# Causal masks placed side by side on TensorE, and an input tile transposed right behind the query rows

## The chip, the core and the metric

The kernel runs on one core of a Trainium2 chip. The metric is the time of one launch on the device in microseconds (us), lower is better; of several runs the median counts. The engines are named as in the profile: PE (TensorE, the matmuls), PEld (its weight loads, which can overlap matmuls), DVE (VectorE), ACT (ScalarE), POOL (GpSimd), SP (SyncE, which starts most DMAs).

## What is computed

`x` has 8 batches of 512 rows and 512 columns. Per batch, cut from the reference:

```python
xn = _layernorm(x)
q, k, v = xn @ Wq, xn @ Wk, xn @ Wv          # 8 query heads, 2 key/value heads, 64 columns each
q, k = _apply_rope(q, cos, sin), _apply_rope(k, cos, sin)
scores = where(causal, q @ k.T * DH**-0.5, NEG)
out = softmax(scores) @ v
geo = where(causal, qp[:, None] * kp[None, :], NEG)   # qp, kp: first 3 columns of a head on a direction
geo_out = softmax(geo) @ v
s = (out + head_scales * (geo_out - out)) @ Wo
logits = clip(xn @ gate_w.T, -50, 50); top_w, top_idx = top_k(logits, 2); rw = softmax(top_w)
f = xn @ W.T + (a sparse update of W per expert, weighted by rw, for the two experts of a row)
return x + s * silu(f)
```

## The kernel before, in words

**Stages.** Up to about 111 us the weights and the first batch are prepared; then come 64 heads (8 batches x 8 heads, to about 741 us); then the rows are gathered by expert, multiplied with their expert's matrix, and the outputs are put together (to 1109 us). The change touches the heads and, once, the first head.

**How heads are staged.** Every engine runs its own written-out list of instructions in order, and semaphores join them. The lists are made of steps, one for each head g (0 to 63) and six before g = 0. In step g PE and ACT and DVE work on three heads: the scores of head g+1 (and the first product of g+2), the weights of head g, the values of head g-1. The work of the next batch is dealt out over the steps by `g mod 8` (called the remainder in the prediction): tile t of 128 rows of `x` is normalised (`R_NORM`), transposed and projected on the query columns (`R_XT`, odd steps up to 49, 28 tiles in all), projected on the rest (`R_PB`, even steps), rotated (`rotate`, `R_ROPE`, odd steps) and split in a high and a low part on ACT and POOL (`leading`, `low`). The columns of a finished batch are transposed in remainder 4 (`geo_rows`: TK, TQ), 5 and 6 (`k_rows`: the high parts `kh` and low parts `kl` of keys), and the counts of the routing in remainder 1 (`route`).

**Scores of a head.** A head's 512 x 512 scores are made in row blocks i = 3, 2, 1, 0 of 128 rows, each with P*(i+1) columns. Six groups go to three PSUM banks: s3, s2, s01 (query by key, two matmuls each, L799 and L800) and g3, g2, g01 (the rank-one scores, one matmul, L814). Each block gets its causal mask by one more matmul, identity times a triangle of -1e30, both bf16, over the last 128 columns (L801, L816). s01 and g01 hold two blocks. DVE takes the row maxima (NM, L1382) when `sc_full` is counted up, ACT the exponentials (L1112, L1123), DVE joins both (`combine`, L1401), PE transposes the result (`weight_rows`, to cb), ACT copies it (CTS, L1131), and PE multiplies by V (`values`, L838).

**The work banks.** All other transposes and the projections use two PSUM banks, `work[0]` and `work[1]`, in turn. The list `USES` says in which order, for the whole program: use number u has bank u mod 2, and waits until use u-2 has been emptied. `_step_uses` makes a step's part of the list, and must name the uses in the order in which PE makes them.

**A tile's way.** PE transposes it (`transpose_x`, four matmuls XN), ACT copies the bank to XTH (`x_columns`, L1060, the FP32R part), DVE subtracts to XTL (`low_x`, L1306) and so empties the bank, PE projects (`project_q`, 12 matmuls, L730 to L732). In ACT's step `take_q` or `take_rest` (which empties the bank `pb`, with LG last) stands directly behind the first CTS.

**POOL** in an odd step: one head's rows (KG, L619) after `combine` of the step, the inverse deviation (L602), the low parts of keys (L591) and queries (L596), then indirect DMAs.

Of the kernel before, what the change touches and what calls it, by code (L numbers as in the profile page):

```python
# [64 lines left out]
def _step_uses(g):  # L65
    uses = []
    if 0 <= g < NG - 2:
        uses += [("qt", g + 2)]
    for v, r in ((0, R_K0), (1, R_K1)):
        n = batch_at(g, r)  # L70
        if n is not None:
            uses += [("kh", n, v), ("kl", n, v)]
    n = batch_at(g, R_GEO)
    if n is not None:
        uses += [("tk", n), ("tq", n)]
    if route_at(g) is not None:
        uses += [("route", route_at(g))]
    t = tile_at(g, R_XT)
    if t is not None:
        uses += [("xt", t), ("pa", t)]  # L80
    t = tile_at(g, R_PB)
    if t is not None:
        uses += [("pb", t)]
    n = batch_at(g, R_MAX)
    if n is not None:
        uses += [("mm", n)]
    return uses
# [16 lines left out]
def build(nc, x, Wq, Wk, Wv, Wo, head_scales, gate_w, ffn_W, atoms, expert_atom_weights, importance,  # L104
# [11 lines left out]
    with ExitStack() as ctx:  # L116
# [594 lines left out]
        def _(pe):  # L711
# [74 lines left out]
            def scores(g, group):  # L786
# [8 lines left out]
                bank = SG[BANK[group]]  # L795
                for i, at_ in {"s3": ((3, 0),), "s2": ((2, 0),), "s01": ((1, 0), (0, 2 * P))}[group]:
                    end = at_ + P * (i + 1)
                    q = QT[g % 2][:, i * P:(i + 1) * P]
                    pe.matmul(bank[:, at_:end], q, K1[:, v, 0:end - at_], start=True, stop=False)  # L799
                    pe.matmul(bank[:, at_:end], q, K2[:, v, 0:end - at_], start=False, stop=False)  # L800
                    last = pe.matmul(bank[:, end - P:end], identb[:], maskN[:], start=False, stop=True)  # L801
                last.then_inc(sc_full, 1)

            def rank_one(g, group):
# [6 lines left out]
                bank = SG[BANK[group]]  # L811
                for i, at_ in {"g3": ((3, 0),), "g2": ((2, 0),), "g01": ((1, 0), (0, 2 * P))}[group]:
                    end = at_ + P * (i + 1)
                    pe.matmul(bank[:, at_:end], QG[n % 2][:, i * P:(i + 1) * P], KG[g % 3][:, 0:end - at_],  # L814
                              start=True, stop=False)
                    last = pe.matmul(bank[:, end - P:end], identb[:], maskN[:], start=False, stop=True)  # L816
                last.then_inc(gs_full, 1)

# [47 lines left out]
            def step(g):  # L866
# [4 lines left out]
                if ahead:  # L871
                    scores(g + 1, "s2")
                    rank_one(g + 1, "g3")
                if behind:
                    values(g - 1, 2)
# [4 lines left out]
                if 0 <= g < NG - 2:  # L880
                    q_rows(g + 2)
                if behind:
                    values(g - 1, 1)
# [12 lines left out]
                if route_at(g) is not None:  # L896
                    route_counts(route_at(g))
                t = tile_at(g, R_XT)
                if t is not None:
                    transpose_x(t)  # L900
                if ahead:
# [3 lines left out]
                if -1 <= g < NG - 2:  # L905
                    scores(g + 2, "s3")
                if t is not None:
                    project_q(t)
# [73 lines left out]
            scores(0, "s2")  # L982
            rank_one(0, "g3")
            scores(0, "s01")
            rank_one(0, "g2")
# [69 lines left out]
        def _(act):  # L1055
# [85 lines left out]
            def step(g):  # L1141
# [17 lines left out]
                if 0 <= g < NG - 2:  # L1159
                    rows(("qt", g + 2), QT[g % 2][:], P)  # L1160
                if ahead:
                    exp_rank_one(g + 1, 2)
# [7 lines left out]
                if n is not None:  # L1170
                    geo_copies(n)
                t = tile_at(g, R_XT)
                if t is not None:
                    x_columns(t)
                if ahead:
# [630 lines left out]
```

## Time and profile before

| | |
|---|---|
| runs | 1110.18, 1110.21, 1111.19 us; median 1110.21 |
| profiled execution | 1111.02 us; its span 1109.3 us, mean granted clock 0.968 |
| busy in the span | PE 1001.7 us (90%), PEld 842.2 (76%), DVE 723.6 (65%), ACT 605.3 (55%), POOL 458.4 (41%) |
| heads, 111 to 640 us | PE 487.9 of 529 us, DVE 381.3, ACT 401.4, POOL 249.2; granted clock 1.00 |

The profile is one execution. A timeline row gives the start in us from the span's start, the duration in us, the engine, the line, the operation, output<-inputs with shapes, and in brackets how long the engine stood idle before it and for whom. "x4" is four instructions of one kind taken together. Ends of matmuls are modelled: matmuls overlap their successors, so the distance between starts says more than the durations. Busy time is an average over stages with different limits.

### The profile page before, as it was taken

To read this page: it belongs to the slowest core of one execution; us is meant where nothing else is said; L and a number is where in the kernel's file an instruction comes from. 1 tells how busy PE (TensorE), PEld (TensorE's weight loads), DVE (VectorE), ACT (ScalarE), POOL (GpSimd) and SP (SyncE) were. 2 spreads that over 40 slices of the span, in tenths; PEclk is the share of its full clock that TensorE was granted. 3 is DMA by queue.
4 is the path that set the end of the run, shared out by engine and by line. 5 is a ranking of instruction groups with operands and counts; after the bars stand their busy time and mean duration, and the time that the engine had idled before them with its cause. 6 is when DMAs were issued, how large, how long until landed. Compare 5 with 4: busy or idle time off the path is not lost.

```text
span 1109.3 us, 19565 instructions
## 1 busy us (share of the span) xinstructions
PE 1001.7 (90%) x6584; PEld 842.2 (76%) x6584; DVE 723.6 (65%) x1689; ACT 605.3 (55%) x1732; POOL 458.4 (41%) x411
## 2 busy tenths in 40 slices
PE   2868998998998989998998989888999999999997
PEld 2756787887877877887877878776888888877775
DVE  3594776776776776776776677749444444445777
ACT  2134787787776776776776778756111211113332
POOL 3051244244356455456456243434322223206764
PEclk9787999999999999999999999978999999999999
DMA  8201131231211211121210102347554544449997
GB/s 244 91 1 58 66 107 57 106 105 58 70 49 22 58 43 22 50 50 22 53 47 13 30 20 101 149 148 245 171 161 156 160 159 161 159 147 321 382 394 258
DMA packets 66463, 130.72 MB, mean 118 GB/s; under 512 B 14175, under 2 KB 23583, under 8 KB 65657
## 3 DMA queue, kind: packets, MB, share of 16 engines
q1 hardware_dynamic: 48608, 93.41, 24.0%
q0 software_dynamic: 17760, 36.07, 11.5%
q8 instruction: 57, 0.93, 0.4%
q14 instruction: 38, 0.30, 0.1%
HBM read 76.40 MB, written 53.04 MB: 117 GB/s over the span
## 4 chain that ended last, share of the span: by engine, by line
PE 55%; DVE 16%; ACT 14%; DMA 8%; issue 4%; POOL 1%; SPq 0%; DVEq 0%; POOLq 0%; ACTq 0%
PE O L838 7%; PE sg L1023 5%; PE sg L1024 4%; PE sg L1022 4%; ACT PT L1112 4%; PE work L713 4%; PE cb L713 4%; PE work L730 4%; PE sg L799 3%; PE work L732 3%; PE work L731 3%; DVE NM L1382 3%; DMA FA<-ao_d 3%; ACT GT L1123 2%; PE sg L800 2%
## 5 line engine op out<-in xcount | busy, mean ns | idle before, releaser
L619 POOL TENSOR_SCALAR KG<-KRX,onehot 24x512 fp32r<-24x512 f32 x64 | 100.2, 1565 | 305.2 <-DVE PT L1401 296.2
L1112 ACT ACTIVATE PT<-sg,NM 128x512 f32<-128x512 f32 (+3 forms) x256 | 135.2, 539 | 130.7 <-DVE NM L1382 130.7
L838 PE MATMUL O<-V,CTS 128*128 128x64 f32 x1280 | 173.0, 276 | 0.0
L838 PEld LDWEIGHTS O<-V,CTS 128*128 128x128 f32 x1280 | 165.8, 198 | 2.4
L694 POOL DMA_INDIRECT XG<-xn_d,TLI x71 | 73.5, 1036 | 168.1 <-PE work L713 84.2
L1382 DVE TENSOR_REDUCE NM<-sg 128x1 f32<-128x512 f32 (+3 forms) x256 | 116.3, 475 | 36.9 <-PE sg L801 35.4
L1123 ACT ACTIVATE GT<-sg,NMG 128x512 f32<-128x512 f32 (+3 forms) x256 | 137.3, 550 | 2.6 <-PE sg L816 2.6
L1401 DVE SCALAR_TENSOR_TENSOR PT<-GT,RR,PT 128x512 f32<-128x512 f32 (+3 forms) x256 | 134.3, 546 | 2.3
L1131 ACT ACTIVATE CTS<-cb 128x384 f32<-128x384 f32 (+1 forms) x192 | 105.7, 550 | 16.9 <-PE cb L713 16.7
L799 PE MATMUL sg<-K,QT 128*128 128x512 f32 (+3 forms) x256 | 102.2, 400 | 8.7 <-ACT PT L1112 6.4
L730 PE MATMUL work<-WXH,XTH 128*128 128x512 f32 (+1 forms) x256 | 95.8, 374 | 15.8 <-DVE XTL L1306 15.8
L713 PE MATMUL cb<-ident,PT 128*128 128x128 f32 x640 | 104.8, 280 | 0.0
L1022 PE MATMUL sg<-DPH,XGTH 128*128 x216 | 91.2, 422 | 5.5 <-DVE DPL L1722 3.1
L705 POOL DMA_INDIRECT FY<-y_d,posi x64 | 69.2, 1081 | 60.5 <-DMA y_d<-YG 28.0
L814 PE MATMUL sg<-KG,QG 72*128 72x512 f32 (+3 forms) x256 | 93.6, 395 | 0.1
L1718 DVE TENSOR_SCALAR YG<-sg,GL 128x512 f32<-128x512 f32 x54 | 40.5, 751 | 78.6 <-PE sg L1024 76.5
L1023 PE MATMUL sg<-DPL,XGTH 128*128 x216 | 90.9, 421 | 0.0
L732 PE MATMUL work<-WXH,XTL 128*128 128x512 f32 (+1 forms) x256 | 90.0, 351 | 0.0
L731 PE MATMUL work<-WXL,XTH 128*128 128x512 f32 (+1 forms) x256 | 89.9, 351 | 0.0
L1024 PE MATMUL sg<-DPH,XGTL 128*128 x216 | 87.4, 405 | 0.0
L800 PE MATMUL sg<-K,QT 128*128 128x512 f32 (+3 forms) x256 | 83.3, 326 | 0.0
L1306 DVE TENSOR_TENSOR XTL<-work,XTH 128x512 fp32r<-128x512 f32 x32 | 22.1, 692 | 93.6 <-ACT XTH L1060 93.5
(247 smaller groups left out, 2451.4 us busy)
## 6 DMA issues: line engine op xcount, KB each, us to landing
y_d<-YG SPq DMA_DIRECT2D x71, 256.0 KB, 2.0
xn_d<-XN SPq DMA_DIRECT2D x32, 256.0 KB, 2.0
upd_d<-DP SPq DMA_DIRECT2D x16, 512.0 KB, 2.7
DP<-upd_d SPq DMA_DIRECT2D x4, 2048.0 KB, 10.4
FX<-in_L_attn_x SPq DMA_DIRECT2D x32, 256.0 KB, 8.7
out<-FO SPq DMA_DIRECT2D x32, 256.0 KB, 7.6
X<-in_L_attn_x SPq DMA_DIRECT2D x28, 256.0 KB, 2.7
ao_d<-DP SPq DMA_DIRECT2D x14, 512.0 KB, 3.6
```

What stands on the lines that cost most here:

```text
L713: return pe.transpose(dst, src, ident[0:rows, 0:rows])
L730: pe.matmul(dst, XTH[i][:, c, :], WXH[:, c, cols], start=c == 0, stop=False)
L732: last = pe.matmul(dst, XTL[i][:, c, :], WXH[:, c, cols], start=False, stop=c == NC - 1)
L799: pe.matmul(bank[:, at_:end], q, K1[:, v, 0:end - at_], start=True, stop=False)
L838: last = pe.matmul(O[:, i, :], CTS[:, g % 2, o:o + P], V[:, n % 3, j, h // REP, :], start=j == 0, stop=j == i)
L1022: pe.matmul(dst, XGTH[k][:, c, :], hi, start=c == 0, stop=False)
L1023: pe.matmul(dst, XGTH[k][:, c, :], lo, start=False, stop=False)
L1024: last = pe.matmul(dst, XGTL[k][:, c, :], hi, start=False, stop=c == NC - 1)
L1112: act.activation(PT[g % 2][:, OFF[i]:OFF[i] + w], SG[bank][:, at_:at_ + w], ACT.Exp, bias=NM[:, g % 2, i:i + 1], accum_out=LS[:, g % 2, 0, ...
L1123: act.activation(GT[:, g % 2, OFF[i]:OFF[i] + w], SG[bank][:, at_:at_ + w], ACT.Exp, bias=NMG[:, n % 2, i, h:h + 1], accum_out=LS[:, g % 2 ...
L1382: dve.tensor_reduce(NM[:, g % 2, i:i + 1], SG[bank][:, at_:at_ + P * (i + 1)], axis=AX, op=ALU.max, negate=True).then_inc(nm_made, 1)
L1401: dve.scalar_tensor_tensor(PT[g % 2][:, cols], GT[:, g % 2, cols], RR[:, g % 2, i:i + 1], PT[g % 2][:, cols], ALU.mult, ALU.add).then_inc( ...
```

## The change

Two things are changed. First, the masks: in s01 and g01 the mask of block 1 is followed directly by the mask of block 0, which now opens its accumulation, and block 0's products come behind it. The mask of s2 moves behind the product of g3, in front of g3's own mask (`middle_masks`). s3 and g2 keep their order. No matmul is added or taken away. Second, `transpose_x` on PE moves from behind the key, geo and route transposes to directly behind the query rows, `x_columns` on ACT to directly behind their copy, and `("xt", t)` in the list of banks to directly behind `("qt", g + 2)`. `low_x` on DVE keeps its place.

```diff
@@ _step_uses
     if 0 <= g < NG - 2:
         uses += [("qt", g + 2)]
+    t = tile_at(g, R_XT)
+    if t is not None:
+        uses += [("xt", t)]
...
     t = tile_at(g, R_XT)
     if t is not None:
-        uses += [("xt", t), ("pa", t)]
+        uses += [("pa", t)]
@@ scores (rank_one alike, with one matmul)
-                for i, at_ in {"s3": ((3, 0),), "s2": ((2, 0),), "s01": ((1, 0), (0, 2 * P))}[group]:
+
+                def products(i, at_, first):
                     end = at_ + P * (i + 1)
                     q = QT[g % 2][:, i * P:(i + 1) * P]
-                    pe.matmul(bank[:, at_:end], q, K1[:, v, 0:end - at_], start=True, stop=False)
-                    pe.matmul(bank[:, at_:end], q, K2[:, v, 0:end - at_], start=False, stop=False)
-                    last = pe.matmul(bank[:, end - P:end], identb[:], maskN[:], start=False, stop=True)
-                last.then_inc(sc_full, 1)
+                    pe.matmul(bank[:, at_:end], q, K1[:, v, 0:end - at_], start=first, stop=False)
+                    return pe.matmul(bank[:, at_:end], q, K2[:, v, 0:end - at_], start=False, stop=not first)
+
+                if group != "s01":
+                    products({"s3": 3, "s2": 2}[group], 0, True)
+                    if group == "s3":
+                        mask(group, 3, 0, False).then_inc(sc_full, 1)
+                else:
+                    products(1, 0, True)
+                    mask(group, 1, 0, False)
+                    mask(group, 0, 2 * P, True)
+                    products(0, 2 * P, False).then_inc(sc_full, 1)
+
+            def mask(group, i, at_, first):
+
+                end = at_ + P * (i + 1)
+                return pe.matmul(SG[BANK[group]][:, end - P:end], identb[:], maskN[:], start=first, stop=not first)
+
+            def middle_masks():
+
+                mask("s2", 2, 0, False).then_inc(sc_full, 1)
+                mask("g3", 3, 0, False).then_inc(gs_full, 1)
@@ step on PE
                     scores(g + 1, "s2")
                     rank_one(g + 1, "g3")
+                    middle_masks()
...
                     q_rows(g + 2)
+                t = tile_at(g, R_XT)
+                if t is not None:
+                    transpose_x(t)
                 if behind:
                     values(g - 1, 1)
                     values(g - 1, 0)
...
-                t = tile_at(g, R_XT)
-                if t is not None:
-                    transpose_x(t)
                 if ahead:
                     rank_one(g + 1, "g01")
@@ step on ACT
                     rows(("qt", g + 2), QT[g % 2][:], P)
+                t = tile_at(g, R_XT)
+                if t is not None:
+                    x_columns(t)
                 if ahead:
                     exp_rank_one(g + 1, 2)
...
-                t = tile_at(g, R_XT)
-                if t is not None:
-                    x_columns(t)
```

PE in step 5 (remainder 5), from the query rows (first row) to g01, before. DP holds the columns of queries and keys, XN the tile, cb the transposed weights, sg the scores; the digit behind a name is the buffer:

```order
L713 MATMUL work0<-ident,DP 128x128 [waits work_free0]
L713 MATMUL work0<-ident,DP 128x128 x3
L838 MATMUL O<-V,CTS 128x64 [waits ct_made]
...
L713 MATMUL cb0<-ident,PT1 128x128 x2
L713 MATMUL work1<-ident,DP 128x128 [waits work_free1,khi_made]
L713 MATMUL work1<-ident,DP 128x128 x3
L713 MATMUL work0<-ident,DP 128x128 [waits work_free0,klo_made]
L713 MATMUL work0<-ident,DP 128x128 x3
L713 MATMUL work1<-ident,XN1 128x128 [waits work_free1,xn_made]
L713 MATMUL work1<-ident,XN1 128x128 x3
L814 MATMUL sg2<-KG0,QG0 128x256 [waits l_made]
```

The same place after:

```order
L716 MATMUL work0<-ident,DP 128x128 [waits work_free0]
L716 MATMUL work0<-ident,DP 128x128 x3
L716 MATMUL work1<-ident,XN1 128x128 [waits work_free1,xn_made]
L716 MATMUL work1<-ident,XN1 128x128 x3
L869 MATMUL O<-V,CTS 128x64 [waits ct_made]
...
L716 MATMUL work0<-ident,DP 128x128 [waits work_free0,khi_made]
L716 MATMUL work0<-ident,DP 128x128 x3
L716 MATMUL work1<-ident,DP 128x128 [waits work_free1,klo_made]
L716 MATMUL work1<-ident,DP 128x128 x3
L837 MATMUL sg2<-KG0,QG0 128x256 [waits l_made]
```

The tile's transposes are now the second use of a work bank in the step; the high and low parts of the keys have exchanged banks.

ACT in the same step, before, from the rest of the tile before (`take_rest`, which empties work1):

```order
L1076 ACTIVATE QR0<-work1 128x128 [waits work_full1]
L1077 ACTIVATE V<-work1 128x128
L1078 ACTIVATE LG<-work1 128x8
...
L1096 ACTIVATE QT1<-work0 128x512 [waits work_full0]
L1123 ACTIVATE GT,LS<-sg1,NMG 128x384 [waits gs_full]
L1131 ACTIVATE CTS<-cb0 128x384 [waits ct_full]
L1096 ACTIVATE K1<-work1 128x512 [waits work_full1]
L1096 ACTIVATE K2<-work0 128x512 [waits work_full0]
L1060 ACTIVATE XTH1<-work1 128x512 [waits work_full1]
```

And after:

```order
L1110 ACTIVATE QR0<-work1 128x128 [waits work_full1]
L1111 ACTIVATE V<-work1 128x128
L1112 ACTIVATE LG<-work1 128x8
...
L1130 ACTIVATE QT1<-work0 128x512 [waits work_full0]
L1094 ACTIVATE XTH1<-work1 128x512 [waits work_full1]
L1157 ACTIVATE GT,LS<-sg1,NMG 128x384 [waits gs_full]
L1165 ACTIVATE CTS<-cb0 128x384 [waits ct_full]
L1130 ACTIVATE K1<-work0 128x512 [waits work_full0]
L1130 ACTIVATE K2<-work1 128x512 [waits work_full1]
```

XTH has moved ahead of an exponential (g2), a copy of weights and the two key copies.

PE in step 5, the products and masks of s2 and g3, before:

```order
L799 MATMUL sg1<-K1,QT0 128x384 [waits l_made]
L800 MATMUL sg1<-K2,QT0 128x384
L801 MATMUL sg1<-maskN,identb 128x128
L814 MATMUL sg2<-KG0,QG0 128x512 [waits l_made,kg_made]
L816 MATMUL sg2<-maskN,identb 128x128
```

And after:

```order
L803 MATMUL sg1<-K1,QT0 128x384 [waits l_made]
L804 MATMUL sg1<-K2,QT0 128x384
L837 MATMUL sg2<-KG0,QG0 128x512 [waits l_made,kg_made]
L819 MATMUL sg1<-maskN,identb 128x128
L819 MATMUL sg2<-maskN,identb 128x128
```

s2's mask, whose end lets DVE start on s2, stands one product later, and with it behind that product's waits.

## Rows read from the trace of the kernel before

**Rows 1.** The page's chain that ended last, shares of the span by engine.
```profile
PE 55%; DVE 16%; ACT 14%; DMA 8%; issue 4%; POOL 1%; SPq 0%; DVEq 0%; POOLq 0%; ACTq 0%
```

**Rows 2.** The page's costliest groups: busy, mean | idle before, releaser.
```profile
L730 PE MATMUL work<-WXH,XTH 128*128 128x512 f32 (+1 forms) x256 | 95.8, 374 | 15.8 <-DVE XTL L1306 15.8
...
L1306 DVE TENSOR_TENSOR XTL<-work,XTH 128x512 fp32r<-128x512 f32 x32 | 22.1, 692 | 93.6 <-ACT XTH L1060 93.5
```

**Rows 3.** Timeline of step 27, ACT and PE: start us, us, engine.
```profile
392.07 0.60 ACT L1131 ACTIVATE CTS<-cb 128x512 f32<-128x512 f32 x1 [0.20 <-PE cb L713]
...
392.31 0.78 PE L838 MATMUL O<-V,CTS 128*128 128x64 f32 x6
...
393.72 0.63 ACT L1096 ACTIVATE QT<-work 128x512 fp32r<-128x512 f32 x1
...
396.56 0.51 PE L730 MATMUL work<-WXH,XTH 128*128 128x512 f32 x1 [1.15 <-DVE XTL L1306]
```

**Rows 4.** Timeline of PE in step 37.
```profile
500.54 0.66 PE L713 MATMUL work<-ident,DP 128*128 128x128 f32 x4 [1.82 <-POOL DP L591]
501.03 0.60 PE L713 MATMUL work<-ident,XN 128*128 128x128 f32 x4
501.39 0.36 PE L814 MATMUL sg<-KG,QG 72*128 72x256 f32 x1
...
502.66 0.23 PE L801 MATMUL sg<-maskN,identb 128*128 128x128 bf16 x1
503.10 0.50 PE L730 MATMUL work<-WXH,XTH 128*128 128x512 f32 x1 [0.21 <-DVE XTL L1306]
```

**Rows 5.** Timeline of ACT and PE in step 39.
```profile
519.70 0.59 ACT L1131 ACTIVATE CTS<-cb 128x512 f32<-128x512 f32 x1
...
520.75 0.66 PE L713 MATMUL work<-ident,DP 128*128 128x128 f32 x4 [1.21 <-ACT LG L1078]
...
524.68 0.50 PE L730 MATMUL work<-WXH,XTH 128*128 128x512 f32 x1 [0.33 <-DVE XTL L1306]
```

**Rows 6.** Timeline of POOL and DVE at the end of step 27.
```profile
395.89 1.27 POOL L596 TENSOR_TENSOR DP<-DP 128x512 f32<-128x512 f32 x1
...
396.82 1.02 DVE L1324 TENSOR_TENSOR rt<-QR,rope 128x640 f32<-128x640 f32 x1
...
399.42 0.20 DVE L1388 RECIPROCAL RL<-LS 128x8 f32<-128x8 f32 x1
```

**Rows 7.** Timeline of DVE and POOL in step 51, and all runs of line 1325 (ns min/median/max).
```profile
643.97 2.45 DVE L1325 TENSOR_TENSOR rt<-QR,rope 128x320 f32<-128x320 f32 x1
...
644.80 1.27 POOL L596 TENSOR_TENSOR DP<-DP 128x512 f32<-128x512 f32 x1
...
L1325 DVE TENSOR_TENSOR rt<-QR,rope x32: 478/484/2446, 43.3 to 644.0; 128x320 f32<-128x320 f32 x32
```

**Rows 8.** Timeline of PE in step 28.
```profile
405.84 0.61 PE L713 MATMUL work<-ident,TQ 128*24 128x128 f32 x4 [0.62 <-ACT QT L1096]
```

**Rows 9.** Timeline of PE in step 28, products and masks of s2 and g3.
```profile
400.55 0.34 PE L800 MATMUL sg<-K,QT 128*128 128x384 f32 x1
400.73 0.23 PE L801 MATMUL sg<-maskN,identb 128*128 128x128 bf16 x1
400.77 0.48 PE L814 MATMUL sg<-KG,QG 72*128 72x512 f32 x1
401.09 0.23 PE L816 MATMUL sg<-maskN,identb 128*128 128x128 bf16 x1
```

**Rows 10.** Timeline of weight loads in step 26 and of DVE in step 33.
```profile
386.26 0.19 PEld L799 LDWEIGHTS sg<-K,QT 128*128 128x128 f32 x1 [0.30 <-ACT QT L1096]
...
454.57 0.56 DVE L1382 TENSOR_REDUCE NM<-sg 128x1 f32<-128x384 f32 x1 [0.27 <-PE sg L801]
```

**Rows 11.** Timeline of DVE in step 58.
```profile
694.64 0.20 DVE L1388 RECIPROCAL RL<-LS 128x8 f32<-128x8 f32 x1 [1.47 <-ACT GT L1123]
```

**Rows 12.** 413 to 421 us: PE, PEld, DVE, ACT, POOL busy, then granted clock, DMA, GB/s.
```profile
413.00:421.00 8.00, 6.18 (x37) 5.20 (x37) 2.47 (x6) 5.91 (x20) 6.69 (x6) 0.79 0.07 4
```

More of the change, by code:

```diff
@@ L811, in rank_one, with products @@
                 bank = SG[BANK[group]]
-                for i, at_ in {"g3": ((3, 0),), "g2": ((2, 0),), "g01": ((1, 0), (0, 2 * P))}[group]:
+                def products(i, at_, first):
                     end = at_ + P * (i + 1)
[L814 to L817, printed above, removed]
+                    return pe.matmul(bank[:, at_:end], QG[n % 2][:, i * P:(i + 1) * P], KG[g % 3][:, 0:end - at_],
+                                     start=first, stop=not first)
+                if group != "g01":
+                    products({"g3": 3, "g2": 2}[group], 0, True)
+                    if group == "g2":
+                        mask(group, 2, 0, False).then_inc(gs_full, 1)
+                else:
+                    products(1, 0, True)
+                    mask(group, 1, 0, False)
+                    mask(group, 0, 2 * P, True)
+                    products(0, 2 * P, False).then_inc(gs_full, 1)
             def weight_rows(g, k):
@@ L983, in _ @@
             rank_one(0, "g3")
+            middle_masks()
             scores(0, "s01")
@@ L1160, in step @@
                     rows(("qt", g + 2), QT[g % 2][:], P)
+                t = tile_at(g, R_XT)
+                if t is not None:
+                    x_columns(t)
                 if ahead:
```

## The prediction, made before the changed kernel ran

> **What bounds the kernel now.** I read the page's chain first: PE carries 55% of what ended last, DVE 16% and ACT 14% [rows 1], so a microsecond taken off PE is worth at most one, and in places nothing. Then the costliest groups: before the projection's first matmul (L730) PE stands idle 15.8 us for DVE's low part of the input tile (XTL, L1306), and DVE stands 93.6 us for ACT's copy XTH [rows 2]. These are what the move of the tile could touch. Then I read the timeline step by step. The batches repeat, so g mod 8 ("remainder") names a step. Only odd steps hold a transpose of an input tile: 7 of remainder 1 with heads under way, 6 each of 3, 5 and 7; the three before g = 0 have no query rows, and nothing passes anything there.
>
> **The listed idle time is too short.** It is counted from a modelled end. In step 37 the mask stands at 502.66, a matmul behind a mask starts 0.04 later [rows 9], and the projection starts at 503.10 [rows 4]: 0.40 us lost, listed as 0.21. I add 0.19 to each.
>
> **The tile's transposes move: a new wait.** The work banks alternate. Behind the query rows, the tile gets the bank that the step before last used for `pb`, which ACT empties in `take_rest`, directly behind CTS (weights k = 0). Step 39 shows how long that takes, since its query rows wait for the same thing today: CTS starts at 519.70 and PE goes on at 520.75, 1.05 us later [rows 5]. In step 27 CTS starts at 392.07, so the transposes can start at 393.12; PE is through with the query rows at 392.31 [rows 3]. So in remainders 1, 3 and 5 PE stands for 393.12 - 392.31 = 0.81 us, and values 1 and 0, g2, weight rows 1 and all behind them are queued behind it. In remainder 7 the wait is there already, at the query rows, and none is added.
>
> **What it gives back, by kind of step.**
> - Remainder 3: the projection waits 1.15 + 0.19 = 1.34 [rows 3]. ACT's copy XTH now comes right behind QT: 393.72 + 0.63 + 0.63 = 395.0 at the latest, and XTL (0.69) by 395.7, before PE arrives at 396.56 - 1.34 + 0.81 = 396.03. So 1.34 goes and 0.81 comes: 0.53 for PE.
> - Remainder 7: 0.33 + 0.19 = 0.52 goes [rows 5], nothing comes: 0.52.
> - Remainder 5: PE stands in both orders until POOL has the low part of the keys, at 500.54 [rows 4]. Today the tile's transposes (0.36, from 501.03 to 501.39) come after that wait and the projection waits 0.40 more. After, the transposes and their 0.81 lie before 500.54, where 1.82 was idle: 0.36 + 0.40 = 0.76.
> - Remainder 1: the projection's wait and an earlier one for QT go, 0.81 and the late count rows of the routing come; I reckon 0.1 at PE.
>
> **What is late next.** DVE's `rotate` follows XTL. It does not start earlier for being ready earlier: its tensor_tensor reads two operands in SBUF, and so does POOL's L596. In step 27, L1324 starts at 396.82, before POOL's end at 395.89 + 1.27 = 397.16, and takes 1.02 [rows 6]. In step 51, which has no tile, `rotate` comes early already, and L1325, 0.48 in the median, takes 2.45 us, until 0.35 past POOL's end at 644.80 + 1.27 = 646.07 [rows 7]. In step 27 after the change L1324 would be issued at about 395.8 and end where it ends now. POOL's chain hangs on `combine` of the same step, which nothing makes earlier. So DVE opens step 28 at 399.42 as now [rows 6], and from there it runs without a gap to NM, exp, QT and the wait of PE at 405.84 [rows 8]. PE's 0.53 turns into a longer wait there: remainder 3 gives 0, remainder 1 likewise 0. In remainder 5 the same bound (POOL's end about 1.27 behind 500.54, plus 399.42 - 397.16 = 2.26 from it to the next head) gives 504.1, where PE, today at its projection from 503.10, still has the most of it before it: 0.76 stays. In remainder 7 POOL ends later against the projection, and the bound leaves a part of the 0.52; I take 0.45, between 0.3 and 0.52.
> The Trainium skill, "SBUF — State Buffer", section on the shared port pair, says that a Vector instruction with two SBUF inputs and a GpSimd instruction that reads SBUF exclude each other, and the second waits for the whole of the first. By that rule, the trace agrees: 2.45 us against a median of 0.48. Without it remainder 3 would keep up to 0.53 more, six times, 3.2 us.
>
> **The masks.** 63 heads; three pairs per head come together. A mask itself is cheap, but the matmul behind it shows the load of its weights: from L800 to the second mask of s2 and g3 it takes 401.09 - 400.55 = 0.54 [rows 9]. After, g3's load hides behind L800: 0.18 (L800) + 0.18 x 512 / 384 = 0.24 (g3 without the load) + about 0.055 from mask to mask (128 / 384 of 0.18 = 0.06, less a little) = 0.475, so 0.065 less. The trace shows no mask behind a mask; the bounds are 0.04 (a mask to the next start) and 0.12 (that 0.04 and the load that g3 shows, 0.32 - 0.24 = 0.08) [rows 9], so 0.08 gained to nothing. In s01 and g01 the matmul behind is 128 wide, and loads bound both orders: 0 to 0.02 each. Together 0.02 to 0.12 per head, 0.09 taken, 5.7 us if PE alone set the end.
> It doesn't. Against it stands a delay: s2 is announced only after g3's product, 0.24 us later. DVE waits for it where PE leads: NM in step 33 stands 0.27 for it [rows 10], then exp s2, exp g3 and CTS follow on ACT; CTS has 0.20 slack [rows 3], so it comes 0.04 later than now and not 0.065 earlier. On CTS hangs QT, and on QT the s3 product of the steps of remainder 0 and 2 (a wait of 0.30 in step 26 [rows 10]), the keys of remainder 6, the stall in 1, 3 and 5. In the last heads without tiles the loop is ACT's, and DVE stands 1.47 for it [rows 11]. I take +0.04 for remainder 5 to 6, -0.05 from s01 in remainder 5, and 0 elsewhere: the masks give nothing. Bounds: 5.7 gained, or 50 x 0.24 = 12 lost if there were no slack anywhere.
>
> **Sum.** Six batches x (0.76 + 0.45 - 0.02) = 7.1 us. The profiled execution took 1111.02 us (span 1109.3 and 1.7 around it), 0.8 above the median of 1110.21. One reason may lie at 413 to 421 us, where the granted clock was 0.79, partly the lower level of 1.2 GHz, around the 1.8 us wait [rows 12]; the other batches don't show it. I expect no more of it, since the idle time in that step falls into two pieces; that is in the median already. The experts' stage starts from the last head and shifts with it. 1111.0 - 7.1 = 1103.9; from the median 1103.1. I take 1103.
>
> **Rivals.**
> - *PE is the bound throughout.* For it: 55% of the chain. Then all that PE is given counts: 6 x (0.53 + 0.76 + 0.52 + 0.10) = 11.5, and the masks' 5.7, together 17: 1094, and some 7 less if the new stall is half as long (19 steps x 0.4). Against it: DVE's chain in remainder 4. 1087 to 1098. Chance 0.15.
> - *Slower: the late announcement of s2.* One mechanism: s2's mask behind g3 delays NM, exp s2, exp g3, CTS, and with it QT, the bank that the tile's transposes wait for, and s3. Price 0.24 for each of 50 steps = 12, less 7: +5, 1115. It decides when more than 7.1 / 50 = 0.14 us per step gets through, that is when the slack before CTS is under 0.1 rather than 0.20. For it: DVE waits for s2 in remainders 1 and 5 already. Chance 0.15.
> - *The gains are swallowed.* The tile is ready earlier, but PE stands for the bank what it stood for XTL, and remainder 5 finds another wait behind POOL's (K2's copy, the bank that XTL must empty). Within 2 us of now: 1108 to 1112. Chance 0.10.
> - *Forecast*, 0.60: own range 1099 to 1107.
>
> **Chances.** Under 0.2% (2.2 us) a measurement of this kernel tells nothing from no change. Faster: 0.60 + 0.15 = 0.75, and 0.01 of the third case. Same: 0.09. Slower: 0.15. The range 1096 to 1109 leaves out half of the first rival and the slower one, 0.2.
>
> **What would show it.** In the profile after: the transposes XN of remainders 1, 3 and 5 with a wait for ACT LG of about 0.6 listed; no wait left at L730 in steps with heads; DVE's wait for XTH well under today's 93.6 in all; `rotate` (L1324) stretched to 2 us in remainder 3; PE's wait at TQ in remainder 4 grown from 0.62 to over 1; g3 following L800 after 0.18, the two masks 0.05 apart; NM on s2 waiting more. Eight heads 1.2 us shorter in the middle of the heads. I am wrong if XN starts without a wait, if `rotate` isn't stretched, or if CTS starts later than 1.0 us behind the query rows.

## The result, and the profile after

The changed kernel took 1093.66 us in the median (1090.76 to 1097.93, 4 runs), the kernel before 1110.7 beside it: ratio 0.9835 [0.9803, 0.9867]. Measured again later, 6 runs against 17, it took 1099.27, ratio 0.9869 [0.9832, 0.9905], 14.5 us of 1110. The direction was as forecast. The size was not: 7 us were forecast, the two measurements gave 17.0 and 14.5, and 1093.66 lies below the range of 1096 to 1109.

The page's chain of the kernel after, shares of the span by engine, beside [rows 1], and its costliest groups, beside [rows 2] (busy, mean ns | idle before, releaser):

```profile
PE 50%; DVE 17%; ACT 14%; DMA 10%; issue 5%; POOL 2%; SPq 0%; DVEq 0%; POOLq 0%; ACTq 0%
```
```profile
L733 PE MATMUL work<-WXH,XTH 128*128 128x512 f32 (+1 forms) x256 | 94.2, 368 | 4.7 <-DVE XTL L1340 4.7
```
```profile
L1340 DVE TENSOR_TENSOR XTL<-work,XTH 128x512 fp32r<-128x512 f32 x32 | 22.0, 689 | 50.1 <-ACT XTH L1094 50.1
```

The projection's wait fell from 15.8 to 4.7 us, all of which lies ahead of head 0, and DVE's wait for XTH from 93.6 to 50.1. PE's share of the chain fell by 5 points.

Step 27 of the kernel after, PE and ACT, beside [rows 3] (start us, us, engine):

```profile
382.90 0.62 PE L716 MATMUL cb<-ident,PT 128*128 128x128 f32 x4
383.36 0.60 PE L716 MATMUL work<-ident,DP 128*128 128x128 f32 x4
384.71 0.63 PE L716 MATMUL work<-ident,XN 128*128 128x128 f32 x4 [0.75 <-ACT LG L1112]
```
```profile
383.56 0.60 ACT L1165 ACTIVATE CTS<-cb 128x512 f32<-128x512 f32 x1
...
384.37 0.20 ACT L1112 ACTIVATE LG<-work 128x8 f32<-128x8 f32 x1
...
385.21 0.64 ACT L1130 ACTIVATE QT<-work 128x512 fp32r<-128x512 f32 x1
385.69 0.65 ACT L1094 ACTIVATE XTH<-work 128x512 fp32r<-128x512 f32 x1
```

The tile's transposes wait for the bank that LG empties, 0.75 listed, 1.15 behind the start of CTS (forecast 1.05). The same wait, 0.75, stands in all 19 steps of remainders 1, 3 and 5. The copy XTH comes directly behind QT, and the projection follows without a gap.

DVE and POOL at the end of that step, beside [rows 6], and PE's wait for the bank of TQ one step on, beside [rows 8]:

```profile
387.37 1.97 DVE L1358 TENSOR_TENSOR rt<-QR,rope 128x640 f32<-128x640 f32 x1
```
```profile
387.37 1.28 POOL L599 TENSOR_TENSOR DP<-DP 128x512 f32<-128x512 f32 x1
```
```profile
397.34 0.61 PE L716 MATMUL work<-ident,TQ 128*24 128x128 f32 x4 [0.98 <-ACT QT L1130]
```

`rotate` is stretched from 1.02 to 1.97 us beside POOL's subtraction, and PE stands 0.98 at TQ where it stood 0.62.

The masks of s2 and g3 in that step of the kernel after, beside [rows 9]:

```profile
381.05 0.33 PE L804 MATMUL sg<-K,QT 128*128 128x384 f32 x1
381.23 0.39 PE L837 MATMUL sg<-KG,QG 72*128 72x512 f32 x1
381.46 0.29 PE L819 MATMUL sg<-maskN,identb 128*128 128x128 bf16 x2
381.58 0.83 PE L869 MATMUL O<-V,CTS 128*128 128x64 f32 x6
```

The row of the kernel before that follows its second mask [rows 9]:

```profile
401.16 0.83 PE L838 MATMUL O<-V,CTS 128*128 128x64 f32 x6
```

g3 follows after 0.18, and the two masks take 0.12 from the first's start to the values. From the second product of s2 to the values it is 0.53, where it was 0.61 (400.55 to 401.16).

**A ruler for the rest.** Whole runs are blunt: head 0 begins between 108.5 and 114.6 us in the traces whichever kernel it is, and twelve runs of the kernel before went from 1104.7 to 1116.5. I therefore measure in each trace from the reciprocal RL, which DVE makes once per head, to that of the next head; from head 17 on the steps repeat from batch to batch within 0.1, most within 0.05. Medians over heads 9 to 56, named by the head at which the interval ends (mod 8), in us:

| Kernel | 0 | 1 | 2 | 3 | 4 | 5 | 6 | 7 | eight heads |
|---|---|---|---|---|---|---|---|---|---|
| before | 11.03 | 8.04 | 11.45 | 8.08 | 11.19 | 9.28 | 13.13 | 10.57 | 82.76 |
| masks alone | 11.04 | 7.97 | 11.37 | 8.00 | 11.13 | 9.51 | 13.05 | 10.51 | 82.58 |
| tile alone | 10.65 | 7.91 | 11.45 | 8.12 | 11.17 | 9.28 | 11.73 | 11.14 | 81.46 |
| after | 10.57 | 7.90 | 11.36 | 8.03 | 11.15 | 9.27 | 11.65 | 11.04 | 80.97 |

### The profile page after: what moved, and what is told of

It is laid out like the page before. It is cut to its first block, busy times and chain, and to the rows that moved or that the text cites. A ratio compares the mean times of both kernels' runs of the same rounds, so it can differ in the third digit from the quotient of the medians.

```text
span 1092.3 us, 19565 instructions
## 1 busy us (share of the span) xinstructions
PE 992.1 (91%) x6584; PEld 839.8 (77%) x6584; DVE 735.9 (67%) x1689; ACT 603.4 (55%) x1732; POOL 460.5 (42%) x411
## 4 chain that ended last, share of the span: by engine, by line
PE 50%; DVE 17%; ACT 14%; DMA 10%; issue 5%; POOL 2%; SPq 0%; DVEq 0%; POOLq 0%; ACTq 0%
DMA out<-FO 6%; PE O L869 5%; ACT PT L1146 5%; PE sg L1057 5%; PE sg L1058 4%; PE sg L1056 4%; PE work L716 4%; DVE NM L1416 4%; PE work L733 3%; PE cb L716 3%; PE work L735 3%; PE work L734 3%; ACT GT L1157 3%; PE sg L803 3%; DVE PT L1435 2%
## 5 line engine op out<-in xcount | busy, mean ns | idle before, releaser
L803 PE MATMUL sg<-K,QT 128*128 128x512 f32 (+3 forms) x256 | 101.6, 397 | 9.4 <-ACT PT L1146 7.4
L716 PE MATMUL cb<-ident,PT 128*128 128x128 f32 x640 | 107.1, 283 | 0.0
L819 PE MATMUL sg<-maskN,identb 128*128 128x128 bf16 x512 | 84.9, 227 | 0.0
L1278 ACT ACTIVATE XGTH<-work 128x512 fp32r<-128x512 f32 x52 | 30.6, 593 | 96.2 <-PE work L716 96.2
```

Source lines behind the costliest of these rows:

```text
L716: return pe.transpose(dst, src, ident[0:rows, 0:rows])
```

## The experiments

Diffs are against the changed kernel where nothing else is said. The first four kernels take the change apart.

**e1_before_again** is the kernel before, unchanged.

> The kernel before, unchanged, as a control. In the two profiles the changed kernel is 17.0 us shorter in its span, but only 11.0 of it lies between the reciprocal of head 0 and that of head 63 (624.0 us before, 613.1 after); 3.2 lie ahead of the first head and 2.8 behind the last, where no instruction but the masks of head 0 changed places. Theory A (the heads' order is all that the change touches; the rest is how DMAs happened to land in one execution): the times agree with before, ratio 1.000 within 0.003, and its profile has 624 us between the two reciprocals, while its first reciprocal (112.4 in the one profile) and its end can lie several us off. Theory B (the 6 us outside belong to the change): first reciprocal at 112 and the last stage 373 us long again, each within 0.5.

Measured: 1109.9 (12 runs), ratio 1.0 [0.9972, 1.0029]. So 0.3% is what one comparison can tell here. Eight heads: 82.77. Theory B fails: head 0's reciprocal stands at 110.46 and the span ends 370.5 behind head 63's, so the 6 us by which the first two profiles differ outside the heads don't belong to the change. The 624 of theory A did not come back either: it is 630.3, with two longer stretches of eight heads and 60.84 in the last seven intervals (see "The clock").

**e2_masks_only** leaves the tile in its old place (ACT's `x_columns` and the list of banks likewise).

```
                     q_rows(g + 2)
-                t = tile_at(g, R_XT)
-                if t is not None:
-                    transpose_x(t)
...
                     route_counts(route_at(g))
+                t = tile_at(g, R_XT)
+                if t is not None:
+                    transpose_x(t)
```

> The masks moved as in the change, the tile where it was. The forecast gave the masks 0, with bounds from 5.7 gained to 12 lost. Theory A (s2 announced 0.24 us later uses up the 0.20 before CTS; nothing is gained in most steps): 1108.5 to 1111, heads 623 to 625 us. Theory B (PE is the bound wherever the trace shows it busy, so most of 0.09 us per head counts): 1104 to 1107, heads 618 to 621. Theory C (the steps in which the changed kernel is 0.05 to 0.15 shorter, remainders 0 to 4, are the masks', and a part of remainder 5 and 6): heads about 3 us shorter, 1107.5.

Measured: 1111.4, ratio 1.0007 [0.9978, 1.0036]. The table shows more than the median: six intervals are 0.06 to 0.08 shorter, and the one to head 5 is 0.23 longer. The late announcement shows in DVE's waits for PE between heads 8 and 56: those of NM on s2 grow from 3.5 to 13.8 us in all, while those of NM on s01 fall from 22.2 to 10.9. PE and DVE in step 28, where the interval begins:

```profile
408.46 0.61 PE L713 MATMUL work<-ident,TQ 128*24 128x128 f32 x4 [0.92 <-ACT QT L1127]
```
```profile
401.83 0.19 DVE L1419 RECIPROCAL RL<-LS 128x8 f32<-128x8 f32 x1
...
403.61 0.56 DVE L1413 TENSOR_REDUCE NM<-sg 128x1 f32<-128x384 f32 x1
```

NM on s2 starts 1.78 behind the reciprocal. In the kernel before it starts 1.59 behind (401.01 and 399.42). In the tile-only kernel, whose products of s2 start nearly half a microsecond earlier against the reciprocal (0.41 behind it, 0.87 before), it starts 1.58 behind:

```profile
397.83 0.20 DVE L1418 RECIPROCAL RL<-LS 128x8 f32<-128x8 f32 x1
...
399.41 0.55 DVE L1412 TENSOR_REDUCE NM<-sg 128x1 f32<-128x384 f32 x1
```

The late announcement of s2 costs 0.2 there, and it comes out as a longer wait of PE at TQ (0.62 to 0.92).

**e3_tile_only** moves the tile and leaves the masks (`rank_one` is edited like `scores`).

```
-                    if group == "s3":
-                        mask(group, 3, 0, False).then_inc(sc_full, 1)
+                    mask(group, {"s3": 3, "s2": 2}[group], 0, False).then_inc(sc_full, 1)
...
-                    mask(group, 0, 2 * P, True)
-                    products(0, 2 * P, False).then_inc(sc_full, 1)
+                    products(0, 2 * P, True)
+                    mask(group, 0, 2 * P, False).then_inc(sc_full, 1)
...
-                middle_masks()
```

> The tile's transposes and copy moved as in the change, the masks in their old order. The forecast: 7.1 us less, from remainders 5 (0.76 per batch) and 7 (0.45), 0 from 1 and 3. Theory A: heads 616.9 us, time 1103; per batch -0.75 over the two heads after remainder 5 and -0.45 after 7. Theory B (PE the bound): 1.8 us per batch, heads 612.5, time 1099. In both PE waits for ACT's LG at the tile's transposes in 19 steps, some 0.6 to 0.75 listed.

Measured: 1101.81, ratio 0.9917 [0.9887, 0.9946]. Intervals 6 and 7 together lose 0.83, 0 and 1 together 0.51, 2 to 5 nothing: 1.30 per eight heads.

**e4_pairs_only** has the tile and the masks of s2 and g3 in their old places and puts only the masks of s01 and of g01 side by side (e2's edit, and e3's first and last).

> Only the masks of s01 and g01 stand side by side; s2 and g3 keep their own masks behind their products, the tile stays. Theory A (the matmul behind such a mask is 128 wide, weight loads bound both orders): 0 to 0.02 us per group, at most 2.5 us in all and less on the path: 1109 to 1110.5, and from the first mask to the transposes behind s01 about 0.37 us, as now. Theory B (each mask taken out from between two FP32R matmuls saves a whole hidden load, 0.08): two groups x 63 x 0.08 = 10 us: 1100.

Measured: 1113.54, ratio 1.0022 [0.9997, 1.0047]; eight heads 82.78. The pairs do nothing.

**e6_after_again** is the changed kernel once more, and **e7_tile_middle** has e3's middle edit alone: the change without the pairs.

> The changed kernel, unchanged, on the chip of this call. By the traces of the first six kernels the middle of the heads (head 8 to head 56) takes 80.97 us per eight heads here, 82.77 before: 6 x 1.80 = 10.8 less. Theory S (steady gain only): 1110.2 - 10.8 - 1.0 for the first eight heads = 1098.4. Theory C (clock): each of the four traces with the tile in its old place also holds one to three stretches of about 1.2 us at a lower granted clock in the heads, the two with the moved tile none; that makes about 2.4 more, 1096. Rival (the first measurement is simply right): 1093 to 1094, ratio 0.9835. Head to head 63 without the last seven steps: 556.3 under both S and C.

> The tile moved and the middle masks (s2, g3) side by side, the pairs of s01 and g01 as before. Theory: the pairs give nothing (the pairs alone moved no interval by more than 0.02), all the masks' gain is the middle pair's: eight heads take 80.97 to 81.05 us, as with the whole change, the waits the same. Rival: with PE as the bound everywhere, the pairs are worth 0.02 each after all, 0.3 us per eight heads: 81.3, half way back to the tile alone (81.46).

Measured: 1099.27, ratio 0.9869 [0.9832, 0.9905], and 1099.23, ratio 0.9866 [0.9825, 0.9907]; eight heads 80.99 and 81.01. All that the masks give is the middle pair's. Both times lie above the 1096 and 1098.4 that e6's theories expected.

**The clock.** In nine of twelve traces without an added filler at head 61 the last seven intervals took 59.6 to 60.9 us, in three 55.9 to 56.7. The windows between the reciprocals of heads 60, 61 and 62, of the changed kernel measured again and of its first profile (columns: us, then busy of PE, PEld, DVE, ACT, POOL, granted clock, DMA share, GB/s):

```profile
699.08:707.91 8.83, 7.21 (x34) 6.63 (x34) 4.41 (x12) 6.08 (x20) 6.47 (x6) 0.57 0.05 3
707.91:720.05 12.14, 12.14 (x66) 10.79 (x65) 6.93 (x17) 6.59 (x21) 3.43 (x2) 0.61 0.26 89
```
```profile
696.20:704.67 8.47, 6.86 (x38) 6.25 (x38) 4.40 (x13) 5.91 (x20) 6.46 (x6) 0.60 0.06 3
704.67:712.13 7.46, 7.46 (x64) 6.75 (x63) 6.81 (x17) 6.37 (x21) 1.71 (x2) 1.00 0.43 35
```

A granted clock of 0.6 means mostly the lower level of 1.2 GHz. It falls where PE has just stood 2.67 to 2.94 us for head 61's exponentials, and how long it stays there differs from run to run: in slices of 1 us, 6.8 us in the first profile of the changed kernel and 17.1 in the later one. In the time of one and the same kernel that is 4 to 5 us (56.74 and 60.68 here, 55.87 and 60.84 for the kernel before). In the middle of the heads the same happens in small: stretches of eight heads about 1.2 us longer stand once to three times in each of the four traces that have the tile in its old place and no filler (nine in all), each begun in the interval that holds PE's 1.82 us wait (to head 6) or in the one directly behind it [rows 4, 12]. That wait stands 24 times in these traces, so most of the time nothing follows it. No such stretch stands between heads 0 and 48 of the other traces.

A third wait, of 2.1 to 2.2 us ahead of head 53, stands in nearly all the kernels. These are the windows from the reciprocal of head 52 to that of head 53, in the tile-only kernel, the kernel before and the changed kernel measured again (same columns):

```profile
640.90:650.70 9.80, 8.18 (x47) 7.44 (x48) 7.19 (x27) 7.14 (x22) 4.49 (x4) 0.65 0.17 54
```
```profile
647.60:656.66 9.06, 7.44 (x52) 6.74 (x52) 7.10 (x27) 6.80 (x22) 3.75 (x4) 0.81 0.18 58
```
```profile
635.16:644.21 9.05, 6.29 (x52) 5.40 (x52) 7.09 (x26) 6.69 (x22) 3.75 (x4) 1.00 0.17 58
```

At 0.81 the interval is no longer than at 1.00; at 0.65 it is 0.74 longer, and with the masks alone, also at 0.65, it takes 9.89. So the traces of e2 and e3 carry 0.7 to 0.8 us there that the table's medians don't show. Two kernels fill the first two waits.

**e8_before_filled**, an edit of the kernel before:

```
+                if v == 0 and n > 0:
+                    work_wait(pe, work_free, ("kl", n, v))
+                    for i in range(22):
+                        pe.matmul(wbank(("kl", n, v))[:, 0:P], identb[:], maskN[:], start=True, stop=True)
                 pe.wait_ge(klo_made, n * NI + NI)
```

> The kernel before, with 22 more matmuls (128 columns bf16, 1.2 us, results overwritten) ahead of PE's wait for the low part of the keys in the steps of remainder 5, where PE stood 1.82 us. They change no wait's end. Theory C: the wait of 1.82 is what lowers the granted clock now and then; filled, the seven stretches of eight heads all take 82.7 to 82.8 and none 83.6 to 84.3; median 1 to 3 us under the kernel before, 1108. Rival: the dips come from other waits, or at random: one to three such stretches as before, median within 0.1%. Second rival: the fillers overrun the wait: up to 0.2 per step, 1 us slower.

Measured: 1107.66, ratio 0.9961 [0.9931, 0.9992]. PE around a filled wait:

```profile
411.39 1.40 PE L754 MATMUL work<-maskN,identb 128*128 128x128 bf16 x22 [0.26 <-ACT QT L1100]
412.96 0.66 PE L713 MATMUL work<-ident,DP 128*128 128x128 f32 x4 [0.16 <-POOL DP L591]
```

Eight heads take 82.80, none of the stretches is left, and a kernel that does 22 matmuls more per batch is faster, if only by 4.3 us with an interval from 0.9 to 7.7. By the traces the stretches were nine in four executions, at 1.2 us each 2.7 per execution.

**e9_after_filled**, the changed kernel:

```
+                if g == 60:
+                    work_wait(pe, work_free, ("qt", g + 2))
+                    for i in range(40):
+                        pe.matmul(wbank(("qt", g + 2))[:, 0:P], identb[:], maskN[:], start=True, stop=True)
                 if ahead:
                     scores(g + 1, "s01")
```

> The changed kernel, with 40 more matmuls of the same kind (2.2 us) ahead of PE's wait of 2.67 us for the exponentials of head 61. Traces so far: after that wait the granted clock was 0.52 to 0.60 for one step and 0.62 to 0.64 for the next in four of six (last seven intervals 60.8 us), 0.78 and 1.00 or 0.60 and 1.00 in two (55.9, 56.7). Theory C: filled, the clock stays up, the last seven intervals take 55 to 56 us each time, and the median is 2 to 4 us under the changed kernel's of this call, with a smaller spread. Rival: the clock falls for what lies in a longer stretch around it, and nothing changes.

Measured: 1094.79, ratio 0.9823 [0.9783, 0.9863], 4.5 under the changed kernel measured beside it. The filler and the same two windows:

```profile
699.24 2.40 PE L911 MATMUL work<-maskN,identb 128*128 128x128 bf16 x40
702.34 0.39 PE L803 MATMUL sg<-K,QT 128*128 128x256 f32 x1 [0.70 <-ACT PT L1150]
```
```profile
700.73:707.80 7.07, 6.37 (x61) 5.50 (x59) 4.29 (x13) 5.68 (x20) 5.59 (x6) 1.00 0.06 3
707.80:715.31 7.51, 6.95 (x57) 5.95 (x56) 6.85 (x17) 6.38 (x21) 2.59 (x3) 1.00 0.41 44
```

The clock stays at 1.00, and the last seven intervals take 55.47.

**e13_before_both_fills** is the kernel before with both fillers.

> The kernel before with both fillers: 22 matmuls ahead of the wait for the low part of the keys in remainder 5, and 40 ahead of the wait for the exponentials of head 61. Theory C: eight heads at 82.7 to 82.8 throughout and the last seven intervals 55.5 instead of 60.8: 1107.7 - 5 = 1102.5 to 1104. Set against the changed kernel with its filler (1094.8), which has no stretch at a lower clock either, the difference is the steady gain alone, 10.8 for the middle of the heads and 1 ahead of it: by that 1106. Rival (the fall at head 61 has another cause in the old order): 60.8 stays.

Measured: 1103.82, ratio 0.9915 [0.9891, 0.994]; last seven 55.51. Between heads 0 and 56 no stretch at the lower clock now costs anything on either side of the comparison. The reciprocals of heads 0 and 56 of this kernel, and of the changed one:

```profile
113.60 0.19 DVE L1396 RECIPROCAL RL<-LS 128x8 f32<-128x8 f32 x1
...
680.76 0.20 DVE L1396 RECIPROCAL RL<-LS 128x8 f32<-128x8 f32 x1 [2.26 <-ACT GT L1131]
```
```profile
111.70 0.19 DVE L1422 RECIPROCAL RL<-LS 128x8 f32<-128x8 f32 x1
...
668.05 0.20 DVE L1422 RECIPROCAL RL<-LS 128x8 f32<-128x8 f32 x1 [2.31 <-ACT GT L1157]
```

567.16 against 556.35: 10.8 us of steady gain (e9 gives 556.61, 10.6). Whole runs agree within their intervals: the ratios of e13 and e9, 0.9915 and 0.9823, lie 10 us apart. Tile alone stands at 560.05, of which 0.74 is the lower clock ahead of head 53. Without it 7.9 are the tile's and 3.0 the masks' behind it. My expectation had counted 10.8 for six batches and 1 for the first heads once more on top, 11.8: too much, since the last batch, whose steps hold one tile only, gives just 0.4.

**e15_filled_behind** puts the same 40 matmuls behind the wait instead.

> The changed kernel with the same 40 matmuls directly behind the wait for head 61's exponentials (behind s01), not ahead of it. Theory (what matters is that PE stands for 2.7 us): the clock falls as in the changed kernel, the last seven intervals take 60.5 and the added work 2.2 to 4.4 us on top: 62 to 65, median 1101 to 1104. Rival (it is the added work in that stretch that keeps the clock up, wherever it stands): 57 to 58, median at or under 1099.

Measured: 1097.8, ratio 0.9876 [0.9833, 0.9919]; last seven 59.0. The matmuls and the windows:

```profile
704.72 4.49 PE L913 MATMUL work<-maskN,identb 128*128 128x128 bf16 x40
```
```profile
701.84:713.66 11.82, 10.21 (x84) 9.71 (x84) 4.40 (x12) 5.79 (x20) 6.47 (x6) 0.71 0.04 2
713.66:720.79 7.13, 7.05 (x58) 6.03 (x56) 6.78 (x16) 6.08 (x21) 2.87 (x2) 1.00 0.42 131
```

The median meets the rival's bound of 1099; the last seven intervals lie between its 57 to 58 and the theory's 62 to 65. Uncovered, the wait lets the clock fall as it did without added work. The 40 matmuls take 0.11 each here and 0.06 in e9, and the step takes 11.82, against 7.07 in e9 and 8.83 in the changed kernel. The next step takes 7.13 and not 12.14. It looks as if a dense run of matmuls brings the clock back, but this one trace doesn't show it: the lower level lasts 6.8 us here, and it lasted 6.8 us in the first profile of the changed kernel, which has no added matmul. The same short form may have come up by chance.

**e11_rem5_only** moves the tile in the steps of remainder 5 alone, on PE, on ACT and in the list of banks; in the other steps the tile is in its old place, and so are all the masks (e3's edit). On PE:

```
-                if t is not None:
+                if t is not None and g % H == 5 and g > 0:
                     transpose_x(t)
...
                     route_counts(route_at(g))
+                t = tile_at(g, R_XT)
+                if t is not None and not (g % H == 5 and g > 0):
+                    transpose_x(t)
```

> The kernel before, with the tile's transposes and copies moved in the steps of remainder 5 alone; masks as before. Theory: eight heads take 82.77 - 0.84 = 81.93 us (all of it between the reciprocals 5 and 7), the other 0.5 of the tile's gain being remainder 7's; PE's wait of 1.82 for the low part of the keys becomes 0.42, and with it go the stretches at a lower clock: median 5 x 0.84 and about 2 under before, 1103 to 1106. Rival: the steps' gains hang together, and one alone gives back what the next step waits: 82.3 to 82.8.

Measured: 1103.11, ratio 0.994 [0.9912, 0.9969]; eight heads 81.93, to the hundredth as expected. PE's waits of that step:

```profile
412.07 0.63 PE L716 MATMUL work<-ident,XN 128*128 128x128 f32 x4 [0.75 <-ACT LG L1111]
414.82 0.66 PE L716 MATMUL work<-ident,DP 128*128 128x128 f32 x4 [0.43 <-POOL DP L594]
```

The transposes and their wait now lie inside what was 1.82 of standing.

**e12_small_low** shortens POOL's subtraction of the queries' low part for the third tile of each batch; that part of the output is left undone.

```
+                hh = 1 if i == 2 and n >= 2 else H
-                pool.tensor_tensor(q[:, i, :, 1, :], QK[:, i, 0:QC].rearrange("p (h d) -> p h d", h=H),
+                pool.tensor_tensor(q[:, i, 0:hh, 1, :],
+                                   QK[:, i, 0:hh * DH].rearrange("p (h d) -> p h d", h=hh),
...
```

> The changed kernel, but POOL's subtraction of the queries' low part is cut from 512 to 64 columns for the third tile of each batch from the third on (it leaves that part of the output undone), so that it is over when DVE's rotate of the same step starts. Theory (shared port: rotate is stretched from 1.02 to 1.97 us by it, and this swallows what remainder 3 gave): rotate's first instruction takes 1.0 again, DVE opens the next step up to 0.9 earlier, and remainder 3 keeps its 0.5: the interval to reciprocal 4 falls from 11.15 to 10.3 to 10.7, eight heads 80.2 to 80.6. Rival: rotate falls back to 1.0, but PE sets the step and no interval moves by over 0.05.

Measured: 1094.45, ratio 0.9825 [0.9762, 0.9888]. DVE:

```profile
391.98 1.00 DVE L1360 TENSOR_TENSOR rt<-QR,rope 128x640 f32<-128x640 f32 x1
...
396.90 0.56 DVE L1418 TENSOR_REDUCE NM<-sg 128x1 f32<-128x384 f32 x1 [0.66 <-PE sg L821]
```

`rotate` is back at 1.00, the interval to head 4 falls by 0.97 to 10.18, and that to head 5 grows by 0.76 to 10.03: eight heads 80.78, 0.2 less. POOL's subtraction did hold DVE; with it gone DVE stands 0.66 for PE's mask of s2, and PE sets the step. Its median lies 4.8 us below e6's, measured at another time; by the trace the heads give 2.4 of them (553.97 against 556.35 from head 0 to 56), and the rest isn't explained.

What the stretching is can be read from the ends. With the change `rotate` ends 0.69 behind POOL's end (387.37 + 1.97 against 387.37 + 1.28), and in the kernel before 0.68 behind it (396.82 + 1.02 against 397.16, [rows 6]). So the first third of a microsecond of `rotate` runs beside POOL, and the rest waits until POOL is done. The Trainium skill, "SBUF — State Buffer", section "Terms", says that the loser "fully blocks" on the shared port pair. The trace agrees but for that first part: 0.95 is lost, not 1.28.

**e10_late_transposes** takes the changed kernel's new wait away.

```
                     q_rows(g + 2)
-                t = tile_at(g, R_XT)
-                if t is not None:
-                    transpose_x(t)
...
                 if ahead:
                     rank_one(g + 1, "g2")
+                t = tile_at(g, R_XT)
+                if t is not None:
+                    transpose_x(t)
```

> The changed kernel, with the input tile's transposes one place later still: behind values 1 and 0 and g2, ahead of weight rows 1. There the bank is long empty, so the 0.75 us that PE stands for it in remainders 1, 3 and 5 (19 steps) goes. Theory (DVE and POOL set the end there): remainder 5 turns it into a longer wait for POOL's low part of the keys (0.42 becomes about 1.2), remainder 3 into a longer wait at TQ; eight heads stay at 80.9 to 81.0 us. Rival (PE is the bound in remainders 1 and 3): up to 0.8 each comes off, 79.4 to 80.2 per eight heads, 5 to 9 us in all.

Measured: 1097.94, ratio 0.9856 [0.9792, 0.9921]; eight heads 80.79, just under the 80.9 to 81.0 of the theory. Remainder 5 turned the 0.75 into a longer wait for POOL (0.42 to 0.83) and 0.33 for QT. The interval to head 3 lost 0.42, and the one to head 4 took 0.18 of it back.

**e14_late_filled** joins e10 and e9.

> The changed kernel with both improvements: the tile's transposes behind g2 (0.18 us less per eight heads) and the 40 matmuls ahead of the wait for head 61. Theory: they add up. Eight heads at 80.8, the last seven intervals 55.5; median 1 to 1.5 us under the changed kernel with the filler alone (1094.8): 1093.5, ratio 0.981 to 0.984. Rival: the last heads have another wait where the clock falls once the first is filled, 57 to 60.

Measured: 1093.69, ratio 0.9843 [0.9802, 0.9884]; eight heads 80.81, last seven 55.74. It is the lowest median of the experiments, but only 1.1 below e9's, measured at another time, and level with the changed kernel's own first 1093.66; these runs can't tell them apart.

## Why the prediction was right in kind and short in size

- *The tile.* Right in mechanism, and a little short. Forecast per batch 0.76 in remainder 5 and 0.45 in remainder 7; measured 0.83 (e11: 82.76 to 81.93) and 0.47 (the rest of tile alone's 1.30). In all 7.1 forecast, 7.9 measured. The plain difference of 567.16 and 560.05 is 7.1 too, but by luck: it holds the 0.74 of lower clock ahead of head 53. The new wait (0.81 forecast, 0.75 + 0.19 = 0.94 measured), and remainders 1 and 3 giving nothing inside their own intervals, came as written. That PE bounds remainder 3 is refuted by the interval to head 4: 11.17 in tile alone, 11.19 before.
- *Rotate held by POOL.* Right: 1.97 us, and 1.00 without it (e12). What I didn't see is how near the next bound lay: without POOL only 0.2 of the 0.53 would have been kept. The reading of step 51 was short as well. L1325 lost 1.97 us there, more than the 1.27 of L596. Another subtraction of POOL stands directly ahead of L596, and 0.72 + 1.27 = 1.99 fits:

```profile
644.11 0.72 POOL L591 TENSOR_TENSOR DP<-DP 128x256 f32<-128x256 f32 x1
```

  L1325 is listed as starting at 643.97, 0.14 ahead of this row, and was held all the same. So which of two such instructions is the second can't be read from their starts in the profile.
- *The masks.* This step failed: "the masks give nothing". The saving per head was sized right: 0.065 for the middle pair forecast, 0.08 measured both in the rows and in an interval, 0 to 0.02 for the others forecast, none measured. But I let the slack ahead of CTS and DVE's chain swallow it, and it passes through: in six of eight intervals with the masks alone, in five behind the moved tile. The late announcement does cost 0.23, in one interval only, and only while the tile is in its old place. With the tile moved PE leads DVE by nearly half a microsecond more in remainder 4, NM on s2 again starts 1.58 behind the reciprocal, and the 0.23 goes. The 0.53 that I had written off at remainder 3 pays for that. So masks alone give 0.18 per eight heads, behind the moved tile 0.49: the parts don't add, and I had worked them out apart. Forecast 0, measured 3.0 us.
- *The clock.* This step failed too: "I expect no more of it". I saw the 0.79 beside the 1.82 us wait [rows 12] in one batch and took it to be in the median already, as if it would stay there. It does stand in the median of before, and goes with the wait, which the change cuts to 0.42. Forecast 0; filling that wait in the old kernel gave 4.3 us (ratio 0.9961, so 0.9 to 7.7), and the count of stretches in the traces says 2.7. With the steady 10.8 that makes 13.5 to 15.1, against 14.5 measured again, whose own interval goes from 10.5 to 18.6. They agree, but closer than these intervals allow one to claim.
- *What is left.* The first result lies 5.6 us below the second. Their profiled executions lie 4.3 apart: 3.9 are the short and the long form of the fall at head 61 (last seven intervals 56.74 and 60.68), 2.6 the start of head 0 (109.12 and 111.70), and behind head 63 the first is 2.3 longer. Whether the other runs differ in the same way isn't shown, as they have no trace. Nor does the form at head 61 widen the gap to the kernel before in the first profiles: that one had the short form too (55.87).
- *The rivals.* "PE is the bound throughout" named 1094 and was right in number more than in mechanism: remainders 1 and 3 gave none of the 0.53 and none of the 0.10 for the tile, while the clock, which it left out, gave some 3 to 4. "Slower" was real in its mechanism, in one interval of eight.

## What to carry to other kernels

Work out two edits together where one moves an engine's lead over the other: slack that one of them spends may be what the other earns. In this kernel a wait of PE of 1.8 us or more could be worth more than its length, since the granted clock fell behind some of them; look at the granted clock beside each long wait, and price the stretch as something that the change can remove or add. Before two traces are subtracted, look for such a stretch in either: one at head 53 would have moved 0.7 us from the tile to the masks. Where whole runs spread by 1%, measure from one repeating instruction to the next in the trace: a few hundredths per step were readable here where a median could tell 3 us.

## What the runs showed that I had not expected

- Added work made a kernel faster twice: 22 matmuls per batch in a wait of 1.82 us (ratio 0.9961 to the kernel before), and 40 once in the wait at head 61 (1094.79 against 1099.27 of the changed kernel beside it). The matmul of 128 columns took 0.06 us at a granted clock of 1.00 (2.40 for 40) and 0.11 behind the fall (4.49 for 40). The Trainium skill, "TensorE: Matmul & The Clock Gate", section "What you observe", gives the two spacings as 56 and 107 ns; the trace agrees.
- After the same wait of 2.67 to 2.94 us the lower clock lasted one step in some runs and two in others (6.8 and 17.1 us), and the runs lie 4 to 5 us apart for it.
- Two masks side by side in one bank (the pairs of s01 and g01) gave nothing measurable (82.78 against 82.77), side by side in two banks 0.08 us.
